# The router's largest score kept tile by tile, and scores of two tiles in one matmul, in a post-norm layer kernel (one core)

## The chip, the core and the metric

The kernel runs on one core of a Trainium2 chip. A core has four compute engines with instruction queues of their own: TensorE (PE, matmuls; its weight loads are listed as PEld), VectorE (DVE), ScalarE (ACT) and GpSimd (POOL). A fifth queue, SyncE (SP), issues the DMA transfers here. Engines wait for one another by semaphores. Matmul results land in PSUM, everything else that an engine touches lies in SBUF, and larger arrays lie in the chip's main memory.

The metric is the time of one execution on the device in microseconds. Three runs of the kernel before took 2289.61 to 2296.89 us, with a median of 2290.38.

## The reference

The input is a sequence of 8192 tokens with 512 features. A layer of two parts follows: a long convolution with gates, then a layer of experts to which a router sends tokens. After each part the input is added back and the rows are normalised.

```python
u = x @ W_in + b_in
x0, x1, v = split(short_conv(u))             # 3 taps
v = causal_fft_conv(v * x1, filter, filter_bias)
x = layernorm(x + (v * x0) @ W_out + b_out)

# experts: groups of t = 32 neighbouring tokens, 32 experts x 4 sets
logits = einsum('bgtd,des->bgtes', grouped, controller) + tie    # tie: 0 .. 1e-6 over the 32 tokens
perm   = (logits == max(logits, axis=t))     # the token with the largest score in its group, per expert and set
dispatched = einsum('bgtd,bgtes->bgesd', grouped, perm)
inner  = relu(einsum('bgesd,desf->bgesf', dispatched, f1) + bias)
out    = einsum('bgesd,bgtes->bgtd', inner @ f2, perm)
x = layernorm(x + out)
```

The change concerns `logits`, its maximum over the 32 tokens of a group, and the comparison that gives `perm`.

## The kernel before

Four stages run one behind the other, each in a block of its own: the front (input matmul, short convolution, filter), the frequency stage, the output stage (`output_phase`, lines 838 to 1167) and the experts. Only the output stage is touched.

The output stage works on 64 tiles of 128 tokens (`TILES`). Tile n holds the tokens whose number is n modulo 64, so that neighbouring tokens of a sequence lie in neighbouring tiles. A group of 32 neighbouring tokens is therefore spread over 32 tiles, one column in each: tiles 0 to 31 complete one half of the 256 groups, tiles 32 to 63 the other (`HALF`). The largest score of a group can be known only when the 32 tiles of its half are done.

For a tile, TensorE makes the inverse DFT (`conv`, line 982, 8 matmuls), then, after the gates, the product with `W_out` (`out`, lines 89 to 91, 12 matmuls of 512 columns in fp32r parts), then transposes the normalised tile (`turn`, line 999) and multiplies it with the router's matrix (`logits`, line 1006, 4 fp32 matmuls, each of which the profile lists as two passes). The scores land in one PSUM buffer `pl`, expert and set by token.

VectorE gates the tile (`gated`, lines 1094, 1097, 1100), splits off the low part of y (line 84), adds the residual and takes the moments (`moments`, lines 1113, 1115, 1119), scales (`scale`, lines 1105, 1107), and drains the scores (`keep_logits`, line 1129): it adds the tie term and writes them into `logit`, an array of 128 groups x 2 halves x 32 tiles per expert and set. There the scores of one tile lie 64 words apart, and those of one group lie side by side. `choose` (lines 1143, 1145) takes the maximum over 16 groups at a time (`UG`), and compares: 8 units per half. The first half's units run one per tile in the steps 36 to 43, the second half's all in the last step, where each is then stored to memory, transposed (line 1016) and written out in a second form (lines 1061, 1136, with the DMAs of lines 934 and 940).

ScalarE computes an offset (line 1038), rounds y to its high part (line 79), takes the root (line 1044), normalises (line 1048) and copies the transposed tile out of PSUM into `xT` (`keep_x`, line 1055). GpSimd makes the gate and adds the bias.

The order on every engine is written out by hand: a loop over steps n from -1 to 67 in which each engine does fixed pieces of work for tiles n+1, n, n-1, n-2 or n-3. On TensorE a step is `conv(n+1)`, `logits(n-3)`, `out(n)`, `turn(n-2)`. On VectorE it is `gated(n+1)`, `scale(n-1)`, `low_y(n+1)`, `moments(n)`, `keep_logits(n-3)` and a `choose` where one is due. On ScalarE it is `keep_x(n-3)`, `root(n-1)`, `offset(n+2)`, `high_y(n+1)`, `finish(n-1)`. Semaphores only delay this order. Those that the change touches are `xT_ok` (the copy of a transposed tile is there), `l_ps` (scores are in PSUM), `l_ok` (scores have been drained) and `top_ok` (a maximum is there). The logits of a tile wait for its own copy and for the drain of the tile before:

```python
pe.wait_ge(xT_ok, ONE + n + 1)
pe.wait_ge(l_ok, ONE + n)
```

Of the kernel before, what the change touches and what calls it, by code (L numbers as in the profile page):

```python
# [6 lines left out]
ALU = mybir.AluOpType  # L7
# [6 lines left out]
P = 128  # L14
# [17 lines left out]
GT = 32  # L32
# [805 lines left out]
def output_phase(nc, sem, A, S, O):  # L838
# [6 lines left out]
    with ExitStack() as ctx:  # L845
        def sb(name, shape):
            return ctx.enter_context(nc.sbuf_tensor("o_" + name, shape, F32))
# [15 lines left out]
        stats = [sb(f"stats{s}", [P, 6]) for s in range(2)]  # L863
        mv = [sb(f"mv{s}", [P, 4]) for s in range(2)]
        std = [sb(f"std{s}", [P, 1]) for s in range(2)]
        xT = [sb(f"xT{s}", [P, DT, P]) for s in range(2)]
        logit = sb("logit", [P, N1, 2, GT])
        top = [sb(f"top{s}", [P, UG]) for s in range(2)]
        took = [sb(f"took{s}", [P, 4, 2, 2, ES // 2]) for s in range(NK)]
        pc = [ps(f"pc{s}", [P, DT, P]) for s in range(2)]  # L870
        po = [ps(f"po{s}", [P, D]) for s in range(2)]
        px = ps("px", [P, DT, P])
        pl = ps("pl", [P, P])
        pt = [ps(f"pt{s}", [P, 4, ES]) for s in range(2)]

        z_in, x0_in = ([sem(f"o_{n}{s}") for s in range(NZ)] for n in ("z_in", "x0_in"))
# [97 lines left out]
        def _(pe):  # L974
# [24 lines left out]
                    m = pe.transpose(px[:, k, :], res[n % NR][:, k * P:(k + 1) * P], ident[:])  # L999
                m.then_inc(x_turned, 1)  # L1000

            def logits(n):
                pe.wait_ge(xT_ok, ONE + n + 1)
                pe.wait_ge(l_ok, ONE + n)
                for k in range(DT):
                    m = pe.matmul(pl[:], ctrl[:, k, :], xT[n % 2][:, k, :], start=(k == 0), stop=(k == DT - 1))
                m.then_inc(l_ps, 1)

            def turn_take(v):
# [9 lines left out]
            for n in STEPS:  # L1019
                if 0 <= n + 1 < TILES:  # L1020
                    conv(n + 1)
                if 0 <= n - 3 < TILES:
                    logits(n - 3)
                if 0 <= n < TILES:
                    out(n)
                if 0 <= n - 2 < TILES:
                    turn(n - 2)
# [4 lines left out]
        def _(act):  # L1032
# [17 lines left out]

            def keep_x(n):
                act.wait_ge(x_turned, ONE + n + 1)
                if n >= 2:
                    act.wait_ge(l_ps, ONE + n - 1)
                nc.scalar.copy(xT[n % 2][:], px[:]).then_inc(xT_ok, 1)

            def keep_took(v):
                act.wait_ge(t_ps, ONE + v + 1)
# [28 lines left out]
        def _(dve):  # L1087
# [37 lines left out]
                split_low(dve, y_s[n % 2][1][:], y[n % 2][:], y_s[n % 2][0][:]).then_inc(y_low, 1)  # L1125

            def keep_logits(n):
                dve.wait_ge(l_ps, ONE + n + 1)
                dve.tensor_scalar(logit[:, :, n // HALF, n % HALF], pl[:], float(tie[n % HALF]), None, ALU.add
                                  ).then_inc(l_ok, 1)  # L1130

            def keep_took(v):
                dve.wait_ge(took_ok[0], ONE + v + 1)
# [5 lines left out]
            def choose(u):  # L1139
                half, g = u // UNITS, u % UNITS * UG  # L1140
                by_group = logit[:, g:g + UG, half, :]
                dve.wait_ge(l_ok, ONE + (half + 1) * HALF)
                dve.tensor_reduce(top[u % 2][:], by_group, AX.X, ALU.max).then_inc(top_ok, 1)
                dve.wait_ge(top_ok, ONE + u + 1)
                dve.tensor_tensor(by_group, by_group,
                                  top[u % 2][:].rearrange("p (g a) -> p g a", a=1).to_broadcast([P, UG, GT]),
                                  ALU.is_equal).then_inc(take_ok, 1)

            for n in STEPS:
                if 0 <= n + 1 < TILES:  # L1150
                    gated(n + 1)
                if 0 <= n - 1 < TILES:
                    scale(n - 1)
                if 0 <= n + 1 < TILES:
                    low_y(n + 1)
                if 0 <= n < TILES:
                    moments(n)
                if 0 <= n - 3 < TILES:
                    keep_logits(n - 3)
                for u in chosen(n):  # L1160
                    choose(u)
                    if u > UNITS:
                        for b in range(2):
                            keep_took(2 * (u - UNITS - 1) + b)
# [526 lines left out]
```

## Time and profile before

| what | value |
|---|---|
| median of three runs | 2290.38 us |
| the profiled execution, in all / its span | 2293.73 us / 2291.9 us |
| PE, DVE, ACT, POOL busy over the span | 84%, 61%, 41%, 19% |
| the output stage, first to last instruction of TensorE | 1149.7 to 1583.3 us |
| its first logits / first and last drain (line 1129) | 1176.3 / 1182.1 and 1553.7 us |
| line 1143, maximum over 16 groups: count, mean | 16, 670 ns |
| line 1145, comparison: count, mean | 16, 692 ns |
| line 1129, drain of a tile's scores: count, mean | 64, 347 ns |
| first instruction of the experts' stage | 1596.57 us |

Busy time is an average over stages with different limits, so for this change only the output stage counts. A matmul's end is modelled in this profile: a matmul that starts late can be listed as longer, so that a short wait does not show as idle time. Starts are the safer reading, and the rows below are mostly read by their starts. Times in the rows are from the start of the span.

### The profile page before, as it was taken

To read this page: it belongs to the slowest core of one execution; us is meant where nothing else is said; L and a number is where in the kernel's file an instruction comes from. 1 tells how busy PE (TensorE), PEld (TensorE's weight loads), DVE (VectorE), ACT (ScalarE), POOL (GpSimd) and SP (SyncE) were. 2 spreads that over 40 slices of the span, in tenths; PEclk is the share of its full clock that TensorE was granted. 3 is DMA by queue.
4 is the path that set the end of the run, shared out by engine and by line. 5 is a ranking of instruction groups with operands and counts; after the bars stand their busy time and mean duration, and the time that the engine had idled before them with its cause. 6 is when DMAs were issued, how large, how long until landed. Compare 5 with 4: busy or idle time off the path is not lost. (4 is left out here: it accounts for less than half of the span.)

```text
span 2291.9 us, 35132 instructions
## 1 busy us (share of the span) xinstructions
PE 1934.8 (84%) x12598; PEld 1322.7 (58%) x12598; DVE 1405.0 (61%) x2695; ACT 940.8 (41%) x1751; POOL 443.1 (19%) x283
## 2 busy tenths in 40 slices
PE   7999999999999799999789999993767676576444
PEld 6777777777777343444378888883636362252000
DVE  5887778777877354555478889874434354354344
ACT  4444444444444344544345555552323232232222
POOL 1100100010000143554355554530000000000000
PEclk9999999999999899999989999995889887787555
DMA  5233333333422588887587777757798999989999
GB/s 169 74 122 118 113 109 132 112 111 111 138 102 93 171 221 231 222 222 221 158 259 245 239 243 222 238 169 258 248 389 290 390 348 407 404 305 408 375 392 345
DMA packets 306173, 522.66 MB, mean 228 GB/s; under 512 B 27119, under 2 KB 125583, under 8 KB 297682
## 3 DMA queue, kind: packets, MB, share of 16 engines
q1 hardware_dynamic: 296786, 503.63, 65.1%
q10 hardware_dynamic: 9216, 16.78, 1.9%
q8 instruction: 103, 1.69, 0.3%
q14 instruction: 68, 0.56, 0.1%
HBM read 314.50 MB, written 205.82 MB: 227 GB/s over the span
## 5 line engine op out<-in xcount | busy, mean ns | idle before, releaser
L89 PE MATMUL p_pu<-p_xT_high,p_win_high 128*128 128x512 f32 (+1 forms) x816 | 334.8, 410 | 13.5 <-DVE p_win_low L84 13.3
L91 PE MATMUL p_pu<-p_xT_low,p_win_high 128*128 128x512 f32 (+1 forms) x816 | 318.3, 390 | 0.0
L90 PE MATMUL p_pu<-p_xT_high,p_win_low 128*128 128x512 f32 (+1 forms) x816 | 318.3, 390 | 0.0
L422 ACT ACTIVATE p_t<-p_pu,p_tbias,p_taps 128x512 f32<-128x512 f32 x192 | 149.4, 778 | 383.4 <-PE p_pu L91 382.5
L536 DVE SCALAR_TENSOR_TENSOR p_t<-p_pu,p_taps,p_t 128x384 f32<-128x384 f32 (+1 forms) x384 | 210.3, 548 | 6.8
L808 POOL TENSOR_TENSOR q_y<-q_y 128x512 f32<-128x512 f32 x128 | 160.7, 1277 | 191.7 <-DVE q_y L829 191.7
L84 POOL TENSOR_TENSOR p_xT_low<-p_xT,p_xT_high 128x2048 fp32r<-128x2048 f32 (+1 forms) x17 | 75.8, 4458 | 616.7 <-ACT p_xT_high L79 616.7
L89 PEld LDWEIGHTS p_pu<-p_xT_high,p_win_high 128*128 128x128 f32 x816 | 155.0, 190 | 46.6 <-POOL p_xT_low L84 11.5
L91 PEld LDWEIGHTS p_pu<-p_xT_low,p_win_high 128*128 128x128 f32 x816 | 154.3, 189 | 34.3
L90 PEld LDWEIGHTS p_pu<-p_xT_high,p_win_low 128*128 128x128 f32 x816 | 155.1, 190 | 27.2
L1406 PE MATMUL e_pd<-e_taken,e_ff 128*32 128x128 f32 x2048 | 86.8, 324 | 96.7 <-DMA e_ff<-in_L_ffn_f 93.0
L1461 DVE COPY e_taken<-e_pd 128x1024 f32<-128x1024 f32 x64 | 78.4, 1225 | 139.2 <-PE e_pd L1394 139.0
L1394 PE MATMUL e_pd<-e_pick,e_out 64*128 64x128 f32 x1536 | 109.7, 308 | 59.5 <-issue 29.7
L829 DVE TENSOR_TENSOR q_y<-q_pg,q_v 128x512 f32<-128x512 f32 x256 | 157.8, 672 | 1.9 <-PE q_pg L738 1.8
L1406 PEld LDWEIGHTS e_pd<-e_taken,e_ff 128*32 128x32 f32 x2048 | 64.9, 129 | 159.7 <-DMA e_ff<-in_L_ffn_f 146.8
L1394 PEld LDWEIGHTS e_pd<-e_pick,e_out 64*128 64x128 f32 x1536 | 105.7, 220 | 69.3 <-issue 38.6
L1468 ACT COPY e_out<-e_pd 128x1024 f32<-128x1024 f32 x64 | 64.7, 1011 | 188.1 <-PE e_pd L1418 188.1
L713 PE MATMUL q_pv<-q_av,f_fwd 128*64 128x512 f32 x512 | 127.3, 620 | 15.6 <-DMA q_ah<-s_SH 15.6
L536 DVE SCALAR_TENSOR_TENSOR p_t<-p_halo,p_taps,p_t 128x128 f32<-128x128 f32 x192 | 100.2, 527 | 65.0 <-ACT p_t L422 64.5
L536 DVE SCALAR_TENSOR_TENSOR p_t<-p_shared,p_taps,p_t 128x128 f32<-128x128 f32 x192 | 96.8, 508 | 69.9 <-ACT p_t L422 69.5
L982 PE MATMUL o_pc<-o_idft,o_zin 128*128 128x128 f32 x1024 | 127.6, 280 | 12.0 <-DMA o_idft<-in_idft 12.0
L84 DVE TENSOR_TENSOR q_h_b<-q_ph,q_h_a 64x256 fp32r<-64x256 f32 (+1 forms) x64 | 26.8, 418 | 178.3 <-ACT q_h_a L79 178.3
(123 smaller groups left out, 3754.1 us busy)
## 6 DMA issues: line engine op xcount, KB each, us to landing
s_I<-e_out SPq DMA_DIRECT2D x64, 1024.0 KB, 8.2
s_SV<-p_sout SPq DMA_DIRECT2D x128, 256.0 KB, 2.0
q_av<-s_SV SPq DMA_DIRECT2D x64, 512.0 KB, 4.3
s_Z<-q_z SPq DMA_DIRECT2D x128, 256.0 KB, 3.2
o_zin<-s_Z SPq DMA_DIRECT2D x64, 512.0 KB, 3.7
e_ff<-in_L_ffn_f SPq DMA_DIRECT2D x64, 512.0 KB, 9.0
e_inter<-s_I SPq DMA_DIRECT2D x32, 1024.0 KB, 12.8
e_taken<-s_I SPq DMA_DIRECT2D x32, 1024.0 KB, 11.7
```

The lines of the kernel that those rows point to most:

```text
L84: return eng.tensor_tensor(low, x, high.bitcast(F32), ALU.subtract)
L89: pe.matmul(out, a[0], b[0], start=start, stop=False)
L90: pe.matmul(out, a[1], b[0], start=False, stop=False)
L91: return pe.matmul(out, a[0], b[1], start=False, stop=stop)
L422: nc.scalar.activation(t[r][m % 2][:], pu[(W + n) % 3][:], ACT.Identity, bias=tbias[:, w:w + 1], scale=taps[:, w, 2:3]).then_inc(t_ok, 1)
L536: return dve.scalar_tensor_tensor(T[:, c], src, taps[:, w, tap:tap + 1], T[:, c], ALU.mult, ALU.add)
L713: m = pe.matmul(pv[r][a * B:(a + 1) * B, :], fwd[:, 1 if 2 * p + a else 0, r * B:(r + 1) * B], av[s][:, a, :], start=True, stop=True)
L808: pool.tensor_tensor(y[p % NY][:, r, :], y[p % NY][:, r, :], y2[p % NT2][:, r, :], (ALU.subtract, ALU.add)[r]).then_inc(y_ok, 1)
L829: dve.tensor_tensor(into, pg[k % NG][:], v[p % NV][:, half, :], ALU.mult).then_inc(g_used, 1)
L982: m = pe.matmul(pc[n % 2][:, k, :], zin[s][:, r, k * P:(k + 1) * P], idft[s][:, r, :], start=(r == 0), stop=(r == 1))
L1394: m = pe.matmul(pd[:, b, h, k].rearrange("p e g -> p g e"), x[r, a, k * P:(k + 1) * P], chosen[r, a, :].rearrange("p (g e) -> p g e", g=2) ...
L1406: m = pe.matmul(ph[s][r, :], ff[w][:, 0, k * P + e * EF:k * P + (e + 1) * EF], rows[:, k, 4 * i + e, :], start=(k == 0), stop=(k == DT - 1))
```

## The change

Two tiles share one call of the router's matmul: `xT` holds two tiles side by side for each 128 features, `pl` holds two tiles' scores, and `logits(q)` multiplies 256 columns at a time, in the even steps only. It waits for the copies of both tiles and for the drain of the pair before. `xT` has two such pair buffers.

In the even steps VectorE drains both tiles. After each drain it takes the maximum of the scores just written and a running maximum `top` for that half (128 groups per expert and set; for the first tile of a half it is a copy). `top` is complete when the half's last tile is drained. `choose` then only compares, with the part of `top` for its 16 groups. The 16 reductions go; 62 maxima and 2 copies of 128 elements come.

```diff
--- before.py
+++ after.py
@@ -863,14 +863,14 @@
         stats = [sb(f"stats{s}", [P, 6]) for s in range(2)]
         mv = [sb(f"mv{s}", [P, 4]) for s in range(2)]
         std = [sb(f"std{s}", [P, 1]) for s in range(2)]
-        xT = [sb(f"xT{s}", [P, DT, P]) for s in range(2)]
+        xT = [sb(f"xT{s}", [P, DT, 2, P]) for s in range(2)]
         logit = sb("logit", [P, N1, 2, GT])
-        top = [sb(f"top{s}", [P, UG]) for s in range(2)]
+        top = [sb(f"top{s}", [P, N1]) for s in range(2)]
         took = [sb(f"took{s}", [P, 4, 2, 2, ES // 2]) for s in range(NK)]
         pc = [ps(f"pc{s}", [P, DT, P]) for s in range(2)]
         po = [ps(f"po{s}", [P, D]) for s in range(2)]
         px = ps("px", [P, DT, P])
-        pl = ps("pl", [P, P])
+        pl = ps("pl", [P, 2, P])
         pt = [ps(f"pt{s}", [P, 4, ES]) for s in range(2)]
 
         z_in, x0_in = ([sem(f"o_{n}{s}") for s in range(NZ)] for n in ("z_in", "x0_in"))
@@ -999,11 +999,12 @@
                     m = pe.transpose(px[:, k, :], res[n % NR][:, k * P:(k + 1) * P], ident[:])
                 m.then_inc(x_turned, 1)
 
-            def logits(n):
-                pe.wait_ge(xT_ok, ONE + n + 1)
-                pe.wait_ge(l_ok, ONE + n)
+            def logits(q):
+                pe.wait_ge(xT_ok, ONE + 2 * q + 2)
+                pe.wait_ge(l_ok, ONE + 2 * q)
                 for k in range(DT):
-                    m = pe.matmul(pl[:], ctrl[:, k, :], xT[n % 2][:, k, :], start=(k == 0), stop=(k == DT - 1))
+                    m = pe.matmul(pl[:].rearrange("p a t -> p (a t)"), ctrl[:, k, :],
+                                  xT[q % 2][:, k].rearrange("p a t -> p (a t)"), start=(k == 0), stop=(k == DT - 1))
                 m.then_inc(l_ps, 1)
 
             def turn_take(v):
@@ -1019,8 +1020,8 @@
             for n in STEPS:
                 if 0 <= n + 1 < TILES:
                     conv(n + 1)
-                if 0 <= n - 3 < TILES:
-                    logits(n - 3)
+                if 0 <= n - 3 < TILES and n % 2 == 0:
+                    logits((n - 3) // 2)
                 if 0 <= n < TILES:
                     out(n)
                 if 0 <= n - 2 < TILES:
@@ -1050,9 +1051,9 @@
 
             def keep_x(n):
                 act.wait_ge(x_turned, ONE + n + 1)
-                if n >= 2:
-                    act.wait_ge(l_ps, ONE + n - 1)
-                nc.scalar.copy(xT[n % 2][:], px[:]).then_inc(xT_ok, 1)
+                if n >= 4:
+                    act.wait_ge(l_ps, ONE + n // 2 - 1)
+                nc.scalar.copy(xT[n // 2 % 2][:, :, n % 2, :], px[:]).then_inc(xT_ok, 1)
 
             def keep_took(v):
                 act.wait_ge(t_ps, ONE + v + 1)
@@ -1125,9 +1126,15 @@
                 split_low(dve, y_s[n % 2][1][:], y[n % 2][:], y_s[n % 2][0][:]).then_inc(y_low, 1)
 
             def keep_logits(n):
-                dve.wait_ge(l_ps, ONE + n + 1)
-                dve.tensor_scalar(logit[:, :, n // HALF, n % HALF], pl[:], float(tie[n % HALF]), None, ALU.add
-                                  ).then_inc(l_ok, 1)
+                best, now = top[n // HALF], logit[:, :, n // HALF, n % HALF]
+                dve.wait_ge(l_ps, ONE + n // 2 + 1)
+                dve.tensor_scalar(now, pl[:, n % 2], float(tie[n % HALF]), None, ALU.add).then_inc(l_ok, 1)
+                dve.wait_ge(l_ok, ONE + n + 1)
+                if n % HALF:
+                    dve.wait_ge(top_ok, ONE + n)
+                    dve.tensor_tensor(best[:], best[:], now, ALU.max).then_inc(top_ok, 1)
+                else:
+                    dve.tensor_copy(best[:], now).then_inc(top_ok, 1)
 
             def keep_took(v):
                 dve.wait_ge(took_ok[0], ONE + v + 1)
@@ -1139,11 +1146,9 @@
             def choose(u):
                 half, g = u // UNITS, u % UNITS * UG
                 by_group = logit[:, g:g + UG, half, :]
-                dve.wait_ge(l_ok, ONE + (half + 1) * HALF)
-                dve.tensor_reduce(top[u % 2][:], by_group, AX.X, ALU.max).then_inc(top_ok, 1)
-                dve.wait_ge(top_ok, ONE + u + 1)
+                dve.wait_ge(top_ok, ONE + (half + 1) * HALF)
                 dve.tensor_tensor(by_group, by_group,
-                                  top[u % 2][:].rearrange("p (g a) -> p g a", a=1).to_broadcast([P, UG, GT]),
+                                  top[half][:, g:g + UG].rearrange("p (g a) -> p g a", a=1).to_broadcast([P, UG, GT]),
                                   ALU.is_equal).then_inc(take_ok, 1)
 
             for n in STEPS:
@@ -1155,8 +1160,9 @@
                     low_y(n + 1)
                 if 0 <= n < TILES:
                     moments(n)
-                if 0 <= n - 3 < TILES:
-                    keep_logits(n - 3)
+                if 0 <= n - 3 < TILES and n % 2 == 0:
+                    for a in range(2):
+                        keep_logits(n - 4 + a)
                 for u in chosen(n):
                     choose(u)
                     if u > UNITS:
```

Where instructions stand, on TensorE in two following steps of the plain stretch: the last product matmul of a step (line 91), the transposes (`o_px`), the inverse DFT (`o_pc`), the logits (`o_pl`), and the next product's first matmul. Before, in each step:

```order
L91 MATMUL o_po<-t_wout_low,o_y_high 128x512
L999 MATMUL o_px<-t_ident,o_res 128x128 x4
L982 MATMUL o_pc<-o_idft,o_zin 128x128 x8
L1006 MATMUL o_pl<-o_xT,t_ctrl 128x128 x4
L89 MATMUL o_po<-t_wout_high,o_y_high 128x512
```

Now, an odd step and, behind the "...", which leaves out the rest of its product, the even one that follows:

```order
L999 MATMUL o_px<-t_ident,o_res 128x128 x4
L982 MATMUL o_pc<-o_idft,o_zin 128x128 x8
L89 MATMUL o_po<-t_wout_high,o_y_high 128x512
...
L91 MATMUL o_po<-t_wout_low,o_y_high 128x512
L999 MATMUL o_px<-t_ident,o_res 128x128 x4
L982 MATMUL o_pc<-o_idft,o_zin 128x128 x8
L1006 MATMUL o_pl<-o_xT,t_ctrl 128x256 x4
L89 MATMUL o_po<-t_wout_high,o_y_high 128x512
```

The logits stand in every second step, at the same place in it, and are twice as wide.

On VectorE, from the residual sum of a step (`o_res`) over the statistics to the gate of the next tile (`o_y<-o_pc`); before, in each step:

```order
L1113 TENSOR_TENSOR o_res<-o_po,o_res 128x512
L1115 BN_STATS o_stats<-o_res 128x6
L1119 BN_AGGR o_mv<-o_stats 128x2
L1129 TENSOR_SCALAR o_logit<-o_pl 128x128
L1094 TENSOR_TENSOR o_y<-o_pc,t_grow 128x512
```

Now in an even step (the line numbers of the changed kernel are 1 to 7 higher from here on):

```order
L1114 TENSOR_TENSOR o_res<-o_po,o_res 128x512
L1116 BN_STATS o_stats<-o_res 128x6
L1120 BN_AGGR o_mv<-o_stats 128x2
L1131 TENSOR_SCALAR o_logit<-o_pl 128x128
L1135 TENSOR_TENSOR o_top<-o_top,o_logit 128x128
L1131 TENSOR_SCALAR o_logit<-o_pl 128x128
L1135 TENSOR_TENSOR o_top<-o_top,o_logit 128x128
L1095 TENSOR_TENSOR o_y<-o_pc,t_grow 128x512
```

Four instructions stand between the statistics and the next gate in an even step, and none in an odd one, where line 1095 follows line 1120.

On VectorE at the end of the stage, from the last drain on (`o_took` is the second form of the choices); before:

```order
L1129 TENSOR_SCALAR o_logit<-o_pl 128x128 x3
L1143 TENSOR_REDUCE o_top<-o_logit 128x16
L1145 TENSOR_TENSOR o_logit<-o_logit,o_top 128x16x32
L1143 TENSOR_REDUCE o_top<-o_logit 128x16
L1145 TENSOR_TENSOR o_logit<-o_logit,o_top 128x16x32
L1136 TENSOR_SCALAR o_took<-o_pt,t_side 128x8x64 x2
```

Now:

```order
L1131 TENSOR_SCALAR o_logit<-o_pl 128x128
L1135 TENSOR_TENSOR o_top<-o_top,o_logit 128x128
L1131 TENSOR_SCALAR o_logit<-o_pl 128x128
L1135 TENSOR_TENSOR o_top<-o_top,o_logit 128x128
L1150 TENSOR_TENSOR o_logit<-o_logit,o_top 128x16x32 x2
L1143 TENSOR_SCALAR o_took<-o_pt,t_side 128x8x64 x2
```

The reductions between the comparisons are gone, and two maxima stand ahead of the first comparison.

## Rows read from the trace of the kernel before

**Rows 1.** Busy time by stretch; columns: stretch, length, PE, PEld, DVE, ACT, POOL, clock, DMA, GB/s.

```profile
1300.00:1340.00 40.00, 40.00 (x272) 36.11 (x271) 33.07 (x66) 22.86 (x55) 20.95 (x14) 1.00 0.77 242
```

**Rows 2.** Timeline, one tile; columns: start, length, engine, line, operation, tiles, shapes, count.

```profile
1306.57 0.39 PE L91 MATMUL o_po<-t_wout_low,o_y_high 128*128 128x512 f32 x1
...
1307.23 1.95 PE L982 MATMUL o_pc<-o_idft,o_zin 128*128 128x128 f32 x16
...
1308.55 0.35 DVE L1129 TENSOR_SCALAR o_logit<-o_pl 128x128 f32<-128x128 f32 x1
...
1309.05 1.13 PE L1006 MATMUL o_pl<-o_xT,t_ctrl 128*128 128x128 f32 x8
...
1309.22 0.69 DVE L1094 TENSOR_TENSOR o_y<-o_pc,t_grow 128x512 f32<-128x512 f32 x1 [0.32 <-PE o_pc L982]
...
1310.67 0.69 DVE L1100 TENSOR_TENSOR o_y<-o_y,o_offs 128x512 f32<-128x512 f32 x1
...
1311.40 0.62 ACT L79 CAST o_y_high<-o_y 128x512 fp32r<-128x512 f32 x1 [1.26 <-DVE o_y L1100]
...
1311.92 0.82 ACT L1048 ACTIVATE o_res<-o_res,o_mv 128x512 f32<-128x512 f32 x1
...
1312.59 0.39 PE L91 MATMUL o_po<-t_wout_low,o_y_high 128*128 128x512 f32 x1
```

**Rows 3.** Timeline of TensorE, inverse DFT and logits of tile 0, then of tile 1.

```profile
1174.54 1.95 PE L982 MATMUL o_pc<-o_idft,o_zin 128*128 128x128 f32 x16
1176.33 1.06 PE L1006 MATMUL o_pl<-o_xT,t_ctrl 128*128 128x128 f32 x8
...
1180.45 1.95 PE L982 MATMUL o_pc<-o_idft,o_zin 128*128 128x128 f32 x16
1182.61 1.13 PE L1006 MATMUL o_pl<-o_xT,t_ctrl 128*128 128x128 f32 x8 [0.21 <-DVE o_logit L1129]
```

**Rows 4.** Timeline of VectorE in one step with a choice of the first half.

```profile
1400.45 0.34 DVE L1129 TENSOR_SCALAR o_logit<-o_pl 128x128 f32<-128x128 f32 x1
1400.64 0.66 DVE L1143 TENSOR_REDUCE o_top<-o_logit 128x16 f32<-128x512 f32 x1
1401.33 0.69 DVE L1145 TENSOR_TENSOR o_logit<-o_logit,o_top 128x512 f32<-128x512 f32 x1
1401.94 0.68 DVE L1094 TENSOR_TENSOR o_y<-o_pc,t_grow 128x512 f32<-128x512 f32 x1
...
1407.00 0.34 DVE L1129 TENSOR_SCALAR o_logit<-o_pl 128x128 f32<-128x128 f32 x1
```

**Rows 5.** Timeline from the last product to the first comparison of the second half.

```profile
1545.56 0.39 PE L91 MATMUL o_po<-t_wout_low,o_y_high 128*128 128x512 f32 x1
...
1551.27 0.60 PE L999 MATMUL o_px<-t_ident,o_res 128*128 128x128 f32 x4
...
1551.90 0.58 ACT L1055 COPY o_xT<-o_px 128x512 f32<-128x512 f32 x1 [1.69 <-PE o_px L999]
...
1552.54 1.16 PE L1006 MATMUL o_pl<-o_xT,t_ctrl 128*128 128x128 f32 x8 [0.68 <-ACT o_xT L1055]
1553.74 0.37 DVE L1129 TENSOR_SCALAR o_logit<-o_pl 128x128 f32<-128x128 f32 x1 [1.90 <-PE o_pl L1006]
...
1554.86 0.69 DVE L1145 TENSOR_TENSOR o_logit<-o_logit,o_top 128x512 f32<-128x512 f32 x1
```

**Rows 6.** Busy time by stretch, at the start of the second half's choices.

```profile
1558.00:1560.00 2.00, 1.86 (x8) 1.46 (x8) 1.95 (x4) 0.79 (x2) 0.00 (x0) 0.50 0.60 205
```

**Rows 7.** Timeline row of line 365; by form: count | busy us, mean ns | idle.

```profile
81.85 0.59 PE L365 MATMUL p_pf<-p_h,p_w 128*128 128x256 f32 x2
...
L497 DVE TENSOR_TENSOR p_tbias<-p_bin,p_tsum 128x12 f32<-128x12 f32 x1 | 0.2, 170 | 0.0
...
L536 DVE SCALAR_TENSOR_TENSOR p_t<-p_halo,p_taps,p_t 128x128 f32<-128x128 f32 x96 | 51.9, 541 | 65.0 <-ACT p_t L422 64.5
...
L1514 DVE TENSOR_SCALAR e_hid<-e_pd,e_bias 128x128 f32<-128x128 f32 x64 | 22.2, 347 | 98.4 <-PE e_pd L1406 98.0
```

## Prediction

> **What bounds the kernel now.** I read the views in four steps. First the busy time by stretch: between 1300 and 1340 us TensorE is busy for all 40.00 us at the full granted clock of 1.00 (its 2.4 GHz level), VectorE for 33.07, and the DMA engines for 0.77 of the time [rows 1]. So the output stage looks bound by TensorE. The timeline of one tile says more. A tile takes 6.02 us (from one last product matmul, line 91, at 1306.57 to the next at 1312.59). The logits (line 1006) begin at 1309.05, which is 0.15 after VectorE has drained the previous tile's logits from the single PSUM buffer (line 1129, 1308.55 + 0.35) [rows 2]. In the one tile whose logits have no such drain ahead of them (tile 0), they start 1.79 us after the inverse DFT (line 982) instead of 1.82, and their 8 passes take 1.06 instead of 1.13 [rows 2, 3]. That difference of 0.10 us a tile is waiting, although the page shows TensorE as busy. The true loop is: logits, product, VectorE's sum and statistics, drain, next logits. For the second tile the same start is at 2.16 us, 0.37 late, on the same wait [rows 3].
>
> Third, the eight tiles in which the first half's choice is made: there the drain repeats every 6.55 us (1400.45 to 1407.00), VectorE has no gap, and TensorE waits for it [rows 4]. Of the 6.55, the maximum (line 1143) and the comparison (line 1145) take 1.30 us from start to start. Fourth, the end: from the last product matmul at 1545.56 to the first comparison of the second half at 1554.86 a chain of logits, transposes and copies runs with nothing beside it [rows 5], and after it the DMA engines write the choices out, only 0.60 busy between 1558 and 1560 [rows 6].
>
> **The change, part by part.** Unit: a pair of tiles, since the new order repeats every two. Names are those of the lines of before. "Start to start" includes the overlap that the rows show: an independent VectorE instruction starts about 0.08 before the recorded end of the one ahead (line 1145 lasts 0.69, the next starts 0.61 later), a dependent one 0.03 after it (line 1143, 0.66, then 0.69) [rows 4].
>
> *Logits in pairs on TensorE.* The columns are the same; the pass of 256 columns must be priced. An fp32 matmul of that width (line 365) has two passes in 0.59 us of which one lasts 0.38: 0.215 from pass to pass [rows 7]. So 8 passes cost 1.72 to 1.73, where two tiles took 2 x 0.89: 0.06 less per pair. The wait on the drain (`l_ok`) now concerns a pair drained two steps before, so the 2 x 0.10 goes too. TensorE alone: 2 x 6.02 - 0.20 - 0.06 = 11.78 us per pair, against 12.04.
>
> *Drain and maximum on VectorE.* The maximum over 512 elements (16 instructions, line 1143) goes; 64 small ones of 128 elements come, each dependent on the drain ahead of it. Their source steps 64 words per element, and no row shows such a read. Bounds for one: 0.29 from below, on the line between the add of 12 elements (0.170) and that of 512 (0.69) [rows 2, 7]; 0.54 from above, the mean of the slowest 128-element form (line 536, which holds waits) [rows 7]. I take 0.35: the drain itself handles 128 elements with this step on its output, in 0.35 [rows 2], and the same kind of instruction with adjacent output (line 1514) takes 347 ns [rows 7]. Per pair: drain 0.37, maximum 0.27, drain 0.37, maximum 0.27 = 1.28 (0.58 + 2M for a maximum of M). The rest of VectorE's work is 5.06 per tile (line 1094 at 1401.94 to the drain at 1407.00 [rows 4]), so 10.12 + 1.28 = 11.40 per pair: below TensorE's 11.78.
>
> The Trainium skill's Vector Engine (DVE) Microarchitecture Reference, section 5.2, "Measured stream behaviour on trn2", speaks against the change here: a port whose every element hops runs at 1.73 ns per column instead of 1.054, which would make it an estimated 0.29 + 128 x 0.68 ns = 0.38. The drain's 0.35 us against line 1514's 347 ns does not show that cost on the writing side; no row shows the reading side. With 0.38 the loop below would be 11.78, exactly TensorE's, and the forecast about 0.4 us later.
>
> *The new loop.* What stands behind the longer block of drains on VectorE is the next tile's gate, line 1094, then ScalarE's rounding of y (line 79), its normalisation (line 1048), and, in order behind that, its copy of the transposed tile (line 1055), for which the pair's logits wait. In one pair: last product matmul to drain 1.98 (1306.57 to 1308.55); block 1.28; line 1094 to 1100 1.45; to line 79 0.73; to line 1048 0.52 [rows 2]; 0.72 (0.82 less the overlap of 0.10 that line 79 shows) to the copy; copy and release 0.64 (1551.90 to 1552.54 [rows 5]); logits to the last product matmul 3.54 [rows 2] + 0.83 for the wider passes + 0.03, since a release by ScalarE leaves the 8 passes at 1.16 instead of 1.13 [rows 5] = 4.40. Sum 11.72 (11.02 + 2M). It is 0.06 under TensorE's own 11.78, so the cover is thin: each 0.10 us on the maximum beyond 0.38 costs 0.2 per pair.
>
> *Sum over the stage.* Of the 63 steps from tile to tile, 50 are plain: 25 pairs x 0.26 = 6.5 us. Eight steps have the choice of the first half: VectorE per pair 11.40 + 2 x 0.61 for the comparison alone = 12.62, four pairs 50.5 against 8 x 6.55 = 52.4: 1.9 saved. The second tile's late start goes: 0.4.
>
> *The end.* The step of tile 63 has neither an inverse DFT nor, being odd, logits, so its product follows at once. From tile 62's last product matmul (0): drain block done 3.26, tile 62's scaling 0.40 more, its normalisation at 3.71, copy of tile 61 4.43 to 5.01, logits of 60 and 61 at 5.07, done 6.89, transpose of 62, copy at 7.52 (0.63 as 1551.27 to 1551.90 [rows 5]), transpose of 63 at 8.15, copy at 8.78, logits of 62 and 63 at 9.42, drain at 11.46 (1.20 of before + 0.84), then 0.40 + 0.27 + 0.37 + 0.38 to the first comparison: 12.9. Before: 6.02 + 9.30 = 15.32 [rows 2, 5]. Saved 2.4.
>
> *The second half's choices.* Eight maxima of 0.67 leave VectorE, but the DMA engines are full there. Only the hole before they fill (0.60 busy for 2 us) can close: 0 to 0.8, I take 0.2 [rows 6]. No DMA is moved past another and SP's order is the same.
>
> Total: 6.5 + 1.9 + 0.4 + 2.4 + 0.2 = 11.4 us. The profiled execution took 2293.7 us in all (span 2291.9), so it would take 2282.3. The three runs have a median of 2290.4, 3.3 below it, and the difference carries over: 2279.0.
>
> **Rivals.**
> 1. The maximum is slow and the loop through ScalarE binds. For: VectorE gets more work (64 x 0.35 = 22.4 us in, 16 x 0.67 = 10.7 out), and the margin is 0.06. Against: equal times of the strided and the adjacent drain. At M = 0.54 the loop is 12.10, 0.06 per pair worse than before: +1.5, middle 4 x 13.00 - 52.4 = -0.4, end -2.0, start -0.4, DMA -0.2: 2288.9. At 0.45 the loop is 11.92 and the sum -6.9: 2283.5.
> 2. The 0.10 us at the logits' start stays, because ScalarE's copy arrives just in time and takes the place of the drain. Then 25 x 0.20 = 5.0 of the 6.5 is lost: 2284. Against: the margin of 0.06, and in before the release came from the drain, 0.15 ahead of the logits, and not from this copy [rows 2].
> 3. Slower than before: VectorE becomes the bound. Price: above M = 0.57 the saved 11.4 is used up (50 plain maxima and 8 in the middle, twice each in the loop's 2M); at M = 0.69, as long as the 512-element add, the loop is 12.40: +9.0, middle +0.8, end -1.7, start and DMA -0.6: 2297.9. Against: no 128-element row comes near it without a wait inside.
> 4. TensorE is bound by columns, its recorded 40 of 40 us are real, and only the 0.06 per pair, the middle and the end are won: 25 x 0.06 + 1.9 + 2.4 = 5.8: 2284.6. Against: tile 0's 1.06 [rows 3].
>
> **How the numbers follow.** Forecast 0.60, with its own range 2277 to 2283 (M from 0.29, total 12.1, with some of the DMA hole closed, to 0.43, where the loop is 11.88 and the total 8.2). Rival 1 0.20, rival 2 0.08, rival 3 0.04, rival 4 0.08. What a measurement of this kernel can tell from no change is about 0.3%, or 6.9 us: below 2283.5 is faster. The forecast gives 0.60 there, the better parts of rivals 1, 2 and 4 another 0.12: faster 0.72, same 0.24, slower 0.04. Range: from 2275.5 (M = 0.29 and the DMA hole closed, 12.7, and the runs' scatter of 1 to 2) to 2287.5, which leaves out the far end of rival 1 and rival 3.
>
> **What would show it.** Right: two tiles 11.8 us apart in the plain stretch; 256-column passes 0.215 apart and no gap ahead of the logits; the maximum near 0.35; 12.6 per pair in the middle; the first comparison of the second half 12.9 us after tile 62's product. Wrong: a maximum over 0.43, a pair at 12.0 or more, or TensorE seen waiting for line 1055's copy in every pair. If the stage shrinks by 11 us and the total does not, the gain was lost in the choices' DMAs or after them.

## The result, and the profile after

The changed kernel takes 2283.48 us (median of 20 runs, 2277.07 to 2288.34); the kernel before took 2288.99 in 20 runs beside it. The ratio is 0.9967 with an interval of 0.9959 to 0.9975: 7.6 us less, between 5.7 and 9.4. The means, 2282.38 and 2290.06, say the same; the two medians lie only 5.5 apart. A second measurement (run e9 below) gave 0.9954 [0.9941, 0.9966]. The forecast was 2279.0; the result lies 4.5 above it, inside the range of 2275.5 to 2287.5, but just above the 2277 to 2283 that the prediction gave its own account. The change makes the kernel faster, by less than forecast.

The profiled execution of after took 2278.97 us, 14.8 less than the one of before, but only 9.2 of that lie between the stage's first tiles and the first comparison of the second half, where code was changed. Of the rest, 3.7 lie in the stage of the experts, which took 695.3 us before, 691.6 after, and 688.6 to 696.3 in the profiles of the experiments, none of which touches it; 2.5 lie ahead of the changed stretch; and the writes of the choices took 0.8 more (below).

The busy view of the plain stretch, which answers to [rows 1] (columns: stretch, its length, busy time of PE, PEld, DVE, ACT, POOL, granted clock, DMA share, GB/s):

```profile
1300.00:1340.00 40.00, 40.00 (x248) 35.33 (x247) 35.27 (x76) 22.75 (x55) 21.93 (x14) 1.00 0.79 246
```

TensorE is busy for all 40.00 us as before, at the same granted clock of 1.00. VectorE rose from 33.07 to 35.27. The view again shows no wait at all. The timeline of one pair of tiles says more, and answers to [rows 2] (start, duration, engine, line; only the rows of the loop, of three engines, set in order of time):

```profile
1301.54 0.40 PE L91 MATMUL o_po<-t_wout_low,o_y_high 128*128 128x512 f32 x1
...
1303.53 0.35 DVE L1131 TENSOR_SCALAR o_logit<-o_pl 128x128 f32<-128x128 f32 x1
1303.91 0.40 DVE L1135 TENSOR_TENSOR o_top<-o_top,o_logit 128x128 f32<-128x128 f32 x1
1304.22 0.38 DVE L1131 TENSOR_SCALAR o_logit<-o_pl 128x128 f32<-128x128 f32 x1
1304.64 0.40 DVE L1135 TENSOR_TENSOR o_top<-o_top,o_logit 128x128 f32<-128x128 f32 x1
1304.95 0.68 DVE L1095 TENSOR_TENSOR o_y<-o_pc,t_grow 128x512 f32<-128x512 f32 x1
...
1306.39 0.69 DVE L1101 TENSOR_TENSOR o_y<-o_y,o_offs 128x512 f32<-128x512 f32 x1
1307.12 0.62 ACT L79 CAST o_y_high<-o_y 128x512 fp32r<-128x512 f32 x1 [2.00 <-DVE o_y L1101]
1307.64 0.81 ACT L1049 ACTIVATE o_res<-o_res,o_mv 128x512 f32<-128x512 f32 x1
1308.36 0.56 ACT L1056 COPY o_xT<-o_px 128x512 f32<-128x512 f32 x1
1309.02 1.95 PE L1006 MATMUL o_pl<-o_xT,t_ctrl 128*128 128x256 f32 x8
...
1313.38 0.40 PE L91 MATMUL o_po<-t_wout_low,o_y_high 128*128 128x512 f32 x1
```

From one last product matmul (line 91) to that of the pair behind it are 1313.38 - 1301.54 = 11.84 us (mean over the stretch 11.833; before, 12.04; forecast, 11.78). The rows are the new loop. Line 91 to drain 1.99, block of drains and maxima 1303.53 to 1304.95 = 1.42, the y chain 1.44, then 0.73, 0.52 and 0.72 through ScalarE to the copy of line 1056, 0.66 to the logits, and 4.36 to the last product matmul. They add to 11.84, the whole period, as the starts of any closed loop do. That this loop binds is seen in the links: apart from the block, none is more than 0.02 longer than in [rows 2] and [rows 5], so none holds slack; run e4 below tests it. The 8 passes of the logits take 1.95, though their columns allow 1.89 (run e2 below). That 0.06 is read here as the wait for the copy, recorded as busy time; it is nearly the whole 0.066 between this pair and that of e2.

The tile view of the logits gives the price that the prediction had to guess (durations in ns, least/median/most):

```profile
L1131 DVE TENSOR_SCALAR o_logit<-o_pl x64: 343/370/394, 1185.3 to 1542.3; 128x128 f32<-128x128 f32 x64
L1135 DVE TENSOR_TENSOR o_top<-o_top,o_logit x62: 375/393/398, 1186.3 to 1542.7; 128x128 f32<-128x128 f32 x62
```

A maximum lasts 0.393 us, not 0.35. In the middle, where the first half's choice is made, VectorE has no gap, as in [rows 4]; its rows over one pair:

```profile
1399.88 0.35 DVE L1131 TENSOR_SCALAR o_logit<-o_pl 128x128 f32<-128x128 f32 x1
...
1401.31 0.68 DVE L1150 TENSOR_TENSOR o_logit<-o_logit,o_top 128x512 f32<-128x512 f32 x1
1401.91 0.68 DVE L1095 TENSOR_TENSOR o_y<-o_pc,t_grow 128x512 f32<-128x512 f32 x1
...
1406.96 0.66 DVE L1150 TENSOR_TENSOR o_logit<-o_logit,o_top 128x512 f32<-128x512 f32 x1
1407.54 0.68 DVE L1095 TENSOR_TENSOR o_y<-o_pc,t_grow 128x512 f32<-128x512 f32 x1
...
1412.60 0.35 DVE L1131 TENSOR_SCALAR o_logit<-o_pl 128x128 f32<-128x128 f32 x1
```

Drain to drain is 12.72 us a pair: 10.11 of other work, the block of 1.43, two comparisons of 0.60 and 0.58. Before it was 2 x 6.55 = 13.10. The end, which answers to [rows 5]:

```profile
1529.85 0.39 PE L91 MATMUL o_po<-t_wout_low,o_y_high 128*128 128x512 f32 x1
...
1533.70 0.81 ACT L1049 ACTIVATE o_res<-o_res,o_mv 128x512 f32<-128x512 f32 x1 [1.45 <-DVE o_mv L1108]
1534.42 0.56 ACT L1056 COPY o_xT<-o_px 128x512 f32<-128x512 f32 x1
1535.03 1.99 PE L1006 MATMUL o_pl<-o_xT,t_ctrl 128*128 128x256 f32 x8 [1.13 <-ACT o_xT L1056]
1536.87 0.60 PE L999 MATMUL o_px<-t_ident,o_res 128*128 128x128 f32 x4
1537.50 0.59 ACT L1056 COPY o_xT<-o_px 128x512 f32<-128x512 f32 x1 [0.68 <-PE o_px L999]
1538.23 0.63 PE L999 MATMUL o_px<-t_ident,o_res 128*128 128x128 f32 x4 [0.77 <-ACT o_xT L1056]
1538.90 0.59 ACT L1056 COPY o_xT<-o_px 128x512 f32<-128x512 f32 x1 [0.81 <-PE o_px L999]
1539.54 1.99 PE L1006 MATMUL o_pl<-o_xT,t_ctrl 128*128 128x256 f32 x8 [0.68 <-ACT o_xT L1056]
1541.57 0.37 DVE L1131 TENSOR_SCALAR o_logit<-o_pl 128x128 f32<-128x128 f32 x1 [3.00 <-PE o_pl L1006]
...
1543.07 1.29 DVE L1150 TENSOR_TENSOR o_logit<-o_logit,o_top 128x512 f32<-128x512 f32 x2
```

Tile 62's last product matmul to the first comparison: 13.22 us, 15.3 before. The chain has the links that were forecast. Behind it the hole in the DMA engines' work, 0.60 in [rows 6], is still there, and as deep (columns as in the first fence):

```profile
1546.00:1548.00 2.00, 1.87 (x8) 1.56 (x8) 1.27 (x3) 0.69 (x1) 0.00 (x0) 0.50 0.51 167
1548.00:1550.00 2.00, 1.20 (x7) 1.02 (x7) 1.90 (x3) 0.70 (x2) 0.00 (x0) 0.50 1.03 350
```

### The profile page after: what moved, and what is told of

It reads as the page before. It is cut to its first block and busy times, and to the rows that moved or that the text cites. A ratio compares the mean times of both kernels' runs of the same rounds, so it can differ in the third digit from the quotient of the medians.

```text
span 2277.2 us, 34696 instructions
## 1 busy us (share of the span) xinstructions
PE 1929.8 (85%) x12342; PEld 1310.5 (58%) x12342; DVE 1414.6 (62%) x2743; ACT 938.0 (41%) x1751; POOL 443.1 (19%) x283
## 3 DMA queue, kind: packets, MB, share of 16 engines
q8 instruction: 101, 1.65, 0.3%
## 5 line engine op out<-in xcount | busy, mean ns | idle before, releaser
L89 PE MATMUL p_pu<-p_xT_high,p_win_high 128*128 128x512 f32 (+1 forms) x816 | 334.6, 410 | 13.5 <-DVE p_win_low L84 13.2
L89 PEld LDWEIGHTS p_pu<-p_xT_high,p_win_high 128*128 128x128 f32 x816 | 154.9, 190 | 46.8 <-POOL p_xT_low L84 11.4
L713 PE MATMUL q_pv<-q_av,f_fwd 128*64 128x512 f32 x512 | 128.5, 625 | 14.8 <-DMA q_ah<-s_SH 14.8
```

What stands on the lines that cost most here:

```text
L89: pe.matmul(out, a[0], b[0], start=start, stop=False)
L713: m = pe.matmul(pv[r][a * B:(a + 1) * B, :], fwd[:, 1 if 2 * p + a else 0, r * B:(r + 1) * B], av[s][:, a, :], start=True, stop=True)
```

## The experiments

The theory: a drain wait of 0.10 us a tile went, and the loop through VectorE's block and ScalarE's copy took its place as the bound, because the maximum costs 0.39. The rivals: the wider passes alone brought the gain; or VectorE's total work binds; or the gain has nothing to do with the maximum. All figures in us, one profile each. "Pair" is two plain tiles, "middle" tile 36 to 46 (ten steps, eight of them with a choice), "end" tile 62's last product matmul to the first comparison of the second half, "stretch" tile 4 to that comparison, against before.

| kernel | pair | middle | end | stretch | ratio to before |
|---|---|---|---|---|---|
| before | 12.04 | 64.43 | 15.31 | 0 | 1 |
| after | 11.833 | 62.60 | 13.23 | -8.95 | 0.9967 [0.9959, 0.9975] |
| e1 two buffers | 11.827 | 62.81 | 13.87 | -8.2 | 0.9964 [0.9952, 0.9977] |
| e2 pairs only | 11.767 | 63.32 | 12.61 | -10.4 | 0.9952 [0.9934, 0.997] |
| e3 running only | 12.038 | 62.71 | 15.00 | -2.1 | 0.9989 [0.9977, 1.0002] |
| e4 maximum twice | 12.442 | 65.30 | 14.38 | +9.1 | 1.0032 [1.0021, 1.0044] |
| e5 twice, copy first | 12.15 | 65.06 | 14.30 | +1.9 | 1.001 [0.9999, 1.002] |
| e6 maximum from PSUM | 11.767 | 59.85 | 12.19 | -14.3 | 0.9921 [0.9904, 0.9939] |
| e7 e6 + half units | 11.767 | 58.83 | 12.19 | -15.3 | 0.9934 [0.992, 0.9947] |
| e8 adjacent source | 11.767 | 61.70 | 12.86 | -11.7 | one run, no ratio |

**e1: the kernel before, with a second PSUM buffer for the logits and nothing else.**

```diff
-                pe.wait_ge(l_ok, ONE + n)
+                if n:
+                    pe.wait_ge(l_ok, ONE + n - 1)
-                    m = pe.matmul(pl[:], ctrl[:, k, :], xT[n % 2][:, k, :], start=(k == 0), stop=(k == DT - 1))
+                    m = pe.matmul((pl[:], pt[1][:, 0, :])[n % 2], ctrl[:, k, :], xT[n % 2][:, k, :], start=(k == 0), stop=(k == DT - 1))
...
```

The drain, behind the "...", reads the same two buffers by turns.

> The kernel before, with a second PSUM buffer for the logits (the bank of the choices' transposes, idle until the last step), used by turns: a tile's logits then wait for the drain two tiles back and no longer for the last one. Nothing else moves. Theory (0.10 us a tile at the logits' start is a wait on the drain): plain steps 5.92 us instead of 6.02, the logits' 8 passes 1.06 instead of 1.13; the eight steps with a choice stay near 6.55, since VectorE's own work there is 5.24 + 1.30; the end 9.3 as before; in all 50 x 0.10 + 0.4 = 5.4 us, ratio 0.9976 to the kernel before. Rival (TensorE is bound by its columns and its recorded time is real): steps stay at 6.02, ratio 1.000.

The timeline of e1, one step of one tile:

```profile
1303.11 0.39 PE L91 MATMUL o_po<-t_wout_low,o_y_high 128*128 128x512 f32 x1
...
1305.09 0.35 DVE L1130 TENSOR_SCALAR o_logit<-o_pt 128x128 f32<-128x128 f32 x1
1305.56 1.06 PE L1007 MATMUL o_pl<-o_xT,t_ctrl 128*128 128x128 f32 x8
...
1309.02 0.39 PE L91 MATMUL o_po<-t_wout_low,o_y_high 128*128 128x512 f32 x1
```

A step is 5.91 instead of 6.02, and the 8 passes take 1.06 as tile 0's did [rows 3], with VectorE's work unchanged. So the 0.10 us a tile that the busy view calls work was the wait for the drain; "bound by columns" (rival 4) falls. What the expectation missed is that the middle and the end gain too (1.4 each): TensorE enters the middle with a lead, so that only six of its eight steps are slow, and tile 63's step takes 5.07 instead of 6.01.

**e2 and e3: each half of the change alone.** e2 has the logits in pairs and the reductions of before; e3 has the running maximum and one tile's logits at a time.

```diff
 e2, against after:
-                dve.wait_ge(l_ok, ONE + n + 1)
-                if n % HALF:
...
+                dve.tensor_reduce(top[u % 2][:], by_group, AX.X, ALU.max).then_inc(top_ok, 1)
```

> The changed kernel without its running maximum: logits and drains in pairs, and the reductions over 16 groups as in the kernel before. Theory (the gain comes from pairing; the running maximum only keeps VectorE's middle from growing): plain pairs 11.78 us, middle pairs 13.1 to 13.3 as before (26.2 us per four steps), the first comparison of the second half 13.1 us after tile 62's product; in all about 8.5 us, ratio 0.996, the same as the whole change within 1.5 us. Rival (the running maximum is what wins, by taking 16 reductions off VectorE): ratio 0.998 or more.

> The kernel before with the running maximum alone: logits tile by tile, one buffer, and after each drain a maximum. Theory: plain steps stay at 6.02, since the loop from the drain to the next logits does not hold the maximum and VectorE has room; middle steps 6.55 less 0.70 for the reduction plus 0.5 for the maximum = 6.35, so 1.6 us less over eight; end 0.3 less; ratio 0.999. Rival (the extra 11.7 us of VectorE's work stretch the stage): steps 6.2 or more, ratio 1.004.

The timeline of e2, the logits of a pair and the drains behind them:

```profile
1300.70 1.89 PE L1006 MATMUL o_pl<-o_xT,t_ctrl 128*128 128x256 f32 x8
...
1306.98 0.57 DVE L1130 TENSOR_SCALAR o_logit<-o_pl 128x128 f32<-128x128 f32 x2
1307.65 0.69 DVE L1095 TENSOR_TENSOR o_y<-o_pc,t_grow 128x512 f32<-128x512 f32 x1
```

Without the maxima the passes take 1.89, the pair 11.767, and the block is 0.67 instead of 1.42. The logits start 1.79 behind the inverse DFT, as tile 0's did [rows 3], and three other kernels below (e6, e7 and e8) come to the same 11.767, so it is taken as TensorE's own pace. It is 0.06 under e1's 11.827, which is what the wider passes bring, as forecast. In the changed kernel the running maximum costs just that again (11.833). Alone (e3) it saves about 2 us by the trace, nearly all in the middle; the interval of its ratio takes in 1. The two halves do not add: -10.4 and -2.1 apart, -8.95 together. The maximum takes 25 x 0.066 = 1.65 in the plain pairs and 0.6 at the end, and gives back 0.8 in the middle. By their times e2 and after can't be told apart; by the traces e2 is the better. It gained more than the 8.5 expected, because its end takes 12.61 and not 13.1.

**e4 and e5: what binds when the block grows.** e4 takes each maximum twice. e5 does that too, and moves ScalarE's copy ahead of its normalisation, one step earlier in its order.

```diff
+                    dve.tensor_tensor(twin[n % 2][:], best[:], now, ALU.max).then_inc(twin_ok, 1)
                     dve.tensor_tensor(best[:], best[:], now, ALU.max).then_inc(top_ok, 1)
 e5, on ScalarE, besides:
-                if 0 <= n - 3 < TILES:
-                    keep_x(n - 3)
...
+                if 0 <= n - 2 < TILES:
+                    keep_x(n - 2)
                 if 0 <= n - 1 < TILES:
                     finish(n - 1)
```

> The changed kernel with every maximum done twice (the first into a spare tile), so that VectorE's block in an even step grows by 2 x 0.31 us. Theory (the loop product, statistics, block, gate, ScalarE's rounding and normalisation, ScalarE's copy, logits is what binds): every plain pair grows by the whole 0.62, from 11.83 to 12.45; 15.5 + 2.5 in the middle + 0.6 at the end = 18.6 us over the changed kernel, ratio to the kernel before 1.005. Rival 1 (VectorE's total work binds): a pair is 10.12 + 1.42 + 0.62 = 12.16, 11.4 us over the changed kernel, ratio 1.0015. Rival 2 (there is room on VectorE): no change in plain pairs, ratio 0.998.

> The kernel with every maximum done twice, and on ScalarE the copy of a transposed tile put ahead of the normalisation, one step earlier in its order. Theory (the doubled maximum stretched a pair from 11.83 to 12.44 through ScalarE's normalisation and copy): the 0.72 us of the normalisation leave the loop, which falls to 11.72, and VectorE's own work then sets the pair: 10.12 + 1.42 + 0.62 = 12.16; about 7 us less than with the doubled maximum alone, ratio to the kernel before 1.000. Rival (the pair's logits wait for the drains themselves or VectorE is simply full): the pair stays at 12.44, ratio 1.003.

The waits of e4 between 1200 and 1380 us (who waits for whom, us in total, times, longest):

```profile
PEld o_pl L1008 <- ACT o_xT L1058: 8.8, 15, 0.6
PE o_pl L1008 <- ACT o_xT L1058: 6.0, 15, 0.4
```

and of e5, same stretch:

```profile
PEld o_pl L1008 <- ACT o_xT L1058: 4.5, 14, 0.6
PE o_pl L1008 <- ACT o_xT L1058: 0.4, 1, 0.4
```

The second maximum of a tile starts 0.31 after the first. Two of them lengthen the pair by 0.61, from 11.833 to 12.442: whatever is added to the block comes out in the period, so the loop binds. TensorE is now seen to wait for ScalarE's copy in every pair, 0.4 each. With the copy ahead of the normalisation the matmuls list that wait once, and the weight loads 4.5 us of it instead of 8.8, and the pair falls to 12.15 with VectorE's work the same. There VectorE's sum binds: 10.12 + 1.42 + 0.62 = 12.16. So with the doubled maximum it was the loop through ScalarE that bound. In the changed kernel VectorE's sum is only 11.54, too short to bind. No run moves the copy in the changed kernel itself; that the loop binds there too follows from e4, and from e6 and e8 below, where a shorter block brings the pair to 11.767. The pairs came out as expected. e4's stretch is 9.1 longer, 0.4%, which its ratio's interval holds; the expected 1.005 was too much.

**e6 and e8: the price of the maximum.** e6 takes the maximum from the logits in PSUM, with the tie-break added in the same instruction, so that it neither depends on the drain nor hops through memory; the next pair's logits then wait for the maxima too. e8 keeps the dependence of after, but takes an adjacent source, which leaves the scores out of the maximum.

```diff
 e6:
-                dve.wait_ge(l_ok, ONE + n + 1)
...
-                    dve.tensor_tensor(best[:], best[:], now, ALU.max).then_inc(top_ok, 1)
+                    dve.scalar_tensor_tensor(best[:], pl[:, n % 2], t, best[:], ALU.add, ALU.max).then_inc(top_ok, 1)
 e8:
-                    dve.tensor_tensor(best[:], best[:], now, ALU.max).then_inc(top_ok, 1)
+                    dve.tensor_tensor(best[:], best[:], side_by[:], ALU.max).then_inc(top_ok, 1)
```

> The changed kernel with the maximum taken straight from PSUM (score plus tie, then maximum with the running one, in one instruction), so that it neither waits for the drain nor reads with a step of 64 words. Theory (the drain's and the maximum's block of 1.42 us is what brings the loop to 11.83): block 1.15, loop 11.56, and TensorE's own 11.77 sets the pair, as with pairs only; middle 1.1 less, end 0.25 less; 3 us under the changed kernel, ratio 0.9954. Rival (the 0.06 us a pair over 11.77 is something else in the changed kernel, its wider copies for one): the pair stays at 11.83, ratio 0.9967.

> The changed kernel with the maximum's second source replaced by 128 adjacent words of a constant tile, in place of the scores with their step of 64 words (the choice is then not the router's). Theory (reading with that step costs the maximum about 0.09 us): the maximum lasts 0.30 instead of 0.39, the pair falls to TensorE's 11.77. Rival (the 0.39 is the price of a dependent 128-element instruction): 0.38 or more and a pair of 11.83.

The maximum in the tile view of e8, ns:

```profile
L1136 DVE TENSOR_TENSOR o_top<-o_top,t_ident x62: 291/293/295, 1186.0 to 1539.7; 128x128 f32<-128x128 f32 x62
```

the second of e4's two maxima, which reads the scores with the step of 64 words, but not directly behind the drain that writes them:

```profile
L1138 DVE TENSOR_TENSOR o_top<-o_top,o_logit x62: 367/384/396, 1187.9 to 1562.0; 128x128 f32<-128x128 f32 x62
```

and the block in the timeline of e6:

```profile
1300.00 0.35 DVE L1133 TENSOR_SCALAR o_logit<-o_pl 128x128 f32<-128x128 f32 x1
1300.19 0.28 DVE L1136 SCALAR_TENSOR_TENSOR o_top<-o_pl,o_top 128x128 f32<-128x128 f32 x1
1300.38 0.38 DVE L1133 TENSOR_SCALAR o_logit<-o_pl 128x128 f32<-128x128 f32 x1
1300.60 0.28 DVE L1136 SCALAR_TENSOR_TENSOR o_top<-o_pl,o_top 128x128 f32<-128x128 f32 x1
1300.80 0.67 DVE L1096 TENSOR_TENSOR o_y<-o_pc,t_grow 128x512 f32<-128x512 f32 x1
```

The same instruction takes 0.293 with an adjacent source and 0.393 with one that steps 64 words: the step costs 0.10. That e8's source is also one that was not just written is not the reason, as e4's second maximum still takes 0.384. Without the cost of the step the pair is at once TensorE's own 11.767. e6's block is 0.80 instead of 1.42 (1.15 expected). Most of the 0.62 is not the shorter maximum (2 x 0.11), but the dependence: an instruction that doesn't wait for the one ahead starts 0.2 behind it instead of 0.3 to 0.4, and e8, which keeps the dependence, has a block of 1.21. The plain pair was as expected; the middle (-2.75 against after) and the end (-1.0) gained more than I had allowed, because there VectorE's block lies on the path in full. The 14.3 us of the trace would be a ratio of 0.9938, at the upper end of the measured interval; the expected 0.9954 lies outside it.

**e7: e6, with the first half's comparison in 16 half units, one a tile over 16 tiles, in place of 8 units over 8 tiles.**

```diff
-            u = n - HALF - 4
-            return range(u, u + 1) if 0 <= u < UNITS else range(0)
+            u = n - HALF - 4 - 2 * UNITS
+            return range(u, u + 1) if -2 * UNITS <= u < 0 else range(0)
...
```

> The same as the one with the maximum from PSUM, and the first half's comparisons in 16 pieces of 8 groups, one a step, instead of 8 of 16. Theory (in the middle VectorE is over TensorE's 11.77 by the comparisons, and 16 steps have room for half of one each): VectorE 10.12 + 1.15 + 2 x 0.34 = 11.95 against 11.77, most of it taken up by the lead VectorE has; the 18 steps from tile 36 to 54 take 106 to 107 us instead of 109.9; with the rest 6 us under the changed kernel, ratio 0.994. Rival (the middle's loss is paid back elsewhere): ratio as without it, 0.9954.

The busy view of the middle in e7:

```profile
1380.00:1420.00 40.00, 40.00 (x246) 35.23 (x245) 35.78 (x80) 22.76 (x54) 22.19 (x14) 1.00 0.78 249
```

and in after:

```profile
1380.00:1420.00 40.00, 37.69 (x224) 32.65 (x224) 36.51 (x77) 20.66 (x51) 20.22 (x13) 1.00 0.72 225
```

In e7 TensorE has no gap left in the middle: tile 36 to 54 takes 105.90 (106 to 107 expected), nine pairs of 11.767, against 109.93 in after. Most of that is the shorter block that e7 has from e6, where the same tiles take 106.91; the half units bring 1.0.

**e9 to e11: after, e6 and e7 once more, on one chip.**

> The changed kernel once more, beside the two better ones. Theory (the difference of the two traces from tile 4 to the first comparison of the second half, 9.0 us, is the whole effect, and what the memory writes after it take scatters by 0.8 us without relation to the change): ratio 0.996, plain pairs 11.83, from the first store of choices to the next stage 41.0 to 41.8 us. Rival (part of the 9 us is given back in those writes or in the experts' stage): ratio 0.9967 to 0.998, and 41.7 or more again.

> The maximum from PSUM once more, on the same chip as the half units. Theory: 5.3 us under the changed kernel by the traces, ratio 0.9937. Rival: 0.992, as the first measurement had it.

> The half units once more. Theory: every pair of the stage is TensorE's 11.77 and the 18 steps from tile 36 to 54 take 105.9 us, 1.0 under the maximum from PSUM alone: ratio 0.9933, lowest of the three. Rival: no difference from the maximum from PSUM alone, or slower.

After 0.9954 [0.9941, 0.9966], e6 0.9927 [0.9915, 0.994], e7 0.9914 [0.9898, 0.9931]; the pairs again 11.83, 11.767 and 11.767. Both versions beat the changed kernel. e7 is the lowest here with 2271.39 us, but it was the higher of the two the first time, so the 1.0 us between them is a reading of the traces, not of the times. All three ratios lie lower than the traces make them (0.9960, 0.9938 and 0.9933), and e7's interval leaves its 0.9933 out; no run shows why.

## Why the prediction came out as it did

- **Bound of the plain stretch, drain wait, wider passes: right.** e1 shows 0.107 a tile for the wait (forecast 0.10) and e2 against e1 shows 0.06 a pair for the wider passes (forecast 0.06). TensorE's own pair is 11.767 (forecast 11.78).
- **"I take 0.35" for the maximum: wrong, and the term that misses most.** It measured 0.393, within the bounds of 0.29 and 0.54. By the prediction's own 11.02 + 2M that alone makes the loop 11.81, over TensorE's 11.78. The choice rested on the drain, which writes with this step in the time that an adjacent write takes [rows 2, 7]; a read with the same step is not as cheap. The Trainium skill's Vector Engine (DVE) Microarchitecture Reference, section 5.2, "Measured stream behaviour on trn2", had 1.73 ns per column instead of 1.054 for a source that hops 4 KiB at every element, from which the prediction estimated 0.38. The runs show, at a step of 64 words, 0.393 against 0.293, or 0.78 ns a column more: the page was nearer than the analogy with the drain.
- **Block "1.28": measured 1.42.** From a maximum's start to the next instruction's are 0.31 instead of 0.27, and from the second drain's to its maximum's 0.42 instead of 0.37.
- **The new loop, "11.72", under TensorE's 11.78: the links are right, the order of the two is not.** The block adds 0.14, the other links took 0.02 less: 11.84. So the loop binds by 0.066, and the cover called thin was not there. Plain pairs: 25 x 0.207 = 5.2 instead of 6.5. This is the mechanism of rival 1 at a low price; it was priced at 6.9 saved in all for a maximum of 0.45. It is rival 2 as well, a copy that comes just in time, at a third of its price (0.066 of 0.20 a pair). The sign named for it, TensorE seen waiting for the copy, did not appear, since the wait stands in the passes' 1.95; the period showed it.
- **Middle, 1.9: measured 1.6.** The pair takes 12.72, not 12.62, by the block; the first and last of the four pairs are shorter on TensorE, which makes up for some of it.
- **Second tile's late start, 0.4: about right.** The step in which the second tile's logits come took 6.36 before, 0.34 more than the others; now the first pair runs at 11.77.
- **End, 12.9: measured 13.2.** The links up to the first copy are 0.14 late (the block), the transpose behind a copy starts 0.73 after it instead of 0.63, and the last drains and maxima take 1.50 instead of 1.42. Saved 2.1 instead of 2.4.
- **DMA hole, 0.2: not seen.** It is 0.51 busy after, 0.60 before. First store of the choices to the next stage takes 40.99 before and 41.75 after, but 40.98 to 41.85 over all profiles, and 41.3 in e9, the same kernel as after: too much scatter to show a gain of 0.2 or a loss of 0.8.

By the trace 5.2 + 1.6 + 0.3 + 2.1 = 9.2 of the forecast 11.4. So the mechanism held for the wait and the wider passes, and failed on which of the two loops is the longer. That the total stayed in the range owes to the small size of that miss and to the width of the range, and that it meets rival 1's 2283.5 is chance, as that figure was for a maximum of 0.45. The two measurements say 7.6 (5.7 to 9.4) and 10.5 (7.8 to 13.5), on either side of that. What remains open is the difference between these two, and the scatter of the stages behind.

## What to carry over

Two loops within 1% of each other (11.72 and 11.78) are a tie: add up the slower one with the dearer price of the unknown operation before calling it covered. Before widening an operation to hide a wait, try one more PSUM buffer: here it brought the plain stretch as much as the whole change. Work added to VectorE cost least here where it did not depend on the instruction just ahead of it (a block of 0.80 in e6, 1.21 in e8), so try taking a maximum from the same source as the copy and not from the copy.

## What the runs showed of the hardware

- Reading one of its two sources with a step of 64 words lengthened a 128-element maximum on VectorE from 0.293 (e8) to 0.393 us (after); writing with that step (the drain, which reads PSUM, 0.35 beside 347 ns of an adjacent one [rows 7]) did not show such a cost.
- A 128-element VectorE instruction that is independent of the one ahead starts 0.19 to 0.22 behind it (e6); a maximum that depends on the drain ahead of it 0.38 to 0.42 (after). The 0.08 of overlap that the prediction took from 512-element rows holds behind a small maximum (0.08 to 0.09); behind a drain it was 0.16.
- Eight fp32 passes of 256 columns take 1.89 us when their operands are early, 1.95 when they come just in time (after) and 1.99 when the profile shows a wait ahead of them (the end, e4). A wait of TensorE of 0.06 (after beside e2) or 0.07 (before beside e1) thus stood in the records as work.
